# First layer's softmax attention as one loop over units, an embedding with the patches stationary, and another order in the attention over images

## The diff under test

```diff
...
     nc.scalar.drain()
 
 
-def load_stage(nc, core, dram, tok, patches):
+def load_stage(nc, core, dram, tok, patches, shift):
 
 
     with nc.Block() as block:
         @block.sync
         def _(sp):
+            sp.dma_start(tok[:, :, :], dram["tok"]).then_inc(core.patches_in[4].sem, 16)
+            sp.dma_start(shift[:, :], dram["shift"].broadcast_to([P, 2 * D])).then_inc(core.patches_in[5].sem, 16)
+            for g in (1, 3):
+                sp.dma_start(patches[:, g], dram["patches"][g]).then_inc(core.patches_in[g].sem, 16)
             sp.dma_start(core.con[:, :], dram["con"]).then_inc(core.consts_in.sem, 16)
             sp.dma_start(core.bias[:, :], dram["bias"]).then_inc(core.consts_in.sem, 16)
-            for k in range(0, PK, 2):
-                sp.dma_start(tok[:, k, :], dram["tok"][:, k, :]).then_inc(core.patches_in[k].sem, 16)
-                sp.dma_start(patches[:, k], dram["patches"][k]).then_inc(core.patches_in[k].sem, 16)
 
         @block.vector
         def _(dve):
 
         @block.scalar
         def _(act):
-            for k in range(1, PK, 2):
-                act.dma_start(tok[:, k, :], dram["tok"][:, k, :]).then_inc(core.patches_in[k].sem, 16)
-                act.dma_start(patches[:, k], dram["patches"][k]).then_inc(core.patches_in[k].sem, 16)
+            for g in (0, 2):
+                act.dma_start(patches[:, g], dram["patches"][g]).then_inc(core.patches_in[g].sem, 16)
-def tokenizer(nc, core, dram, tok, patches):
...
-            for i in range(IMAGES if made is None else 0):
+            if first is not None:
+                tok, patches, _ = first
+                pe.wait_ge(core.patches_in[4].sem, 16)
+                for j in range(IMAGES // 2):
+                    if j % 2 == 0:
+                        pe.wait_ge(core.patches_in[j // 2].sem, 16)
+                    if j >= RING:
+                        pe.wait_ge(core.h_ready.sem, core.h_ready.value(0, 2 * (j - RING) + 2))
+                    for k in range(PK):
+                        last = nc.tensor.matmul(back[j % RING][:, 0:D], patches[:, j // 2, k, j % 2 * P:(j % 2 + 1) * P], tok[:, k, :],
+                                                start=k == 0, stop=k == PK - 1)
+                    last.then_inc(core.back_ready.sem, 1)
+                pe.wait_ge(core.consts_in.sem, 32)
+            for i in range(IMAGES if made is None and first is None else 0):
                 if i >= RING:
 
                     pe.wait_ge(core.h_ready.sem, core.h_ready.value(0, i - RING + 1))
                 for m in range(DK):
-                    last = nc.tensor.transpose(back[i % RING][0:rows, m * P:(m + 1) * P],
-                                               yT[:, m, i * SEQ:i * SEQ + rows], ident)
+                    last = nc.tensor.transpose(back[i % RING][0:SEQ, m * P:(m + 1) * P],
+                                               yT[:, m, i * SEQ:i * SEQ + SEQ], ident)
                 last.then_inc(core.back_ready.sem, 1)
...
-            if first:
+            if first is not None:
+                shift = first[2]
+                dve.wait_ge(core.patches_in[5].sem, 16)
+                nc.vector.tensor_tensor(shift[:, 0:D], shift[:, 0:D], shift[:, D:2 * D], ALU.add)
+                dve.drain()
                 dve.wait_ge(core.text_in.sem, 16)
             for i in range(0, IMAGES if made is not None else 0, 4):
                 dve.wait_ge(core.made_in[i // 4].sem, 32)
...
             for i in range(IMAGES if made is None else 0):
-                dve.wait_ge(core.back_ready.sem, core.back_ready.value(0, i + 1))
-                if first:
-                    nc.vector.tensor_copy(h[0:rows, i, :], back[i % RING][0:rows, 0:D]).then_inc(core.h_ready.sem, 1)
+                if first is not None:
+                    dve.wait_ge(core.back_ready.sem, core.back_ready.value(0, i // 2 + 1))
+                    half = slice(i % 2 * PATCHES, (i % 2 + 1) * PATCHES)
+                    nc.vector.tensor_tensor(h[0:PATCHES, i, :], back[i // 2 % RING][half, 0:D], shift[half, 0:D],
+                                            ALU.add).then_inc(core.h_ready.sem, 1)
                 else:
+                    dve.wait_ge(core.back_ready.sem, core.back_ready.value(0, i + 1))
                     nc.vector.tensor_tensor(h[:, i, :], back[i % RING][0:SEQ, 0:D], h[:, i, :],
                                             ALU.add).then_inc(core.h_ready.sem, 1)
...
 
             def fill(step):
                 for job in by_step.get(step, ()):
+                    (value_rows if job[0] == "v" else project)(job)
                     if job[0] == "v" and job[2] == 0:
                         gate_logits(job[1])
-                    (value_rows if job[0] == "v" else project)(job)
-                if step in gates_at:
-                    turn_logits(gates_at[step])
 
...
             for n in range(GROUPS):
                 group_scores(n)
                 fill(n)
-                if n >= 1:
-                    group_values(n - 1)
+                if n >= 2:
+                    group_values(n - 2)
+                if n in gates_at:
+                    turn_logits(gates_at[n])
+            group_values(GROUPS - 2)
             group_values(GROUPS - 1)
             fill(GROUPS)
 
...
             def query(job):
                 _, c, m = job
                 dve.wait_ge(S.projected.sem, S.projected.value(0, number[job] + 1))
+                if c >= 2:
+                    dve.wait_ge(S.scored.sem, S.scored.value(0, PER * (c - 1)))
                 nc.vector.tensor_scalar(qT[c][:, m, :], bank(job), bias(core, "q1", m), None, ALU.add
                                         ).then_inc(S.queries_ready.sem, 1)
...
                 for job in by_step.get(n if n == 0 else n - 1, ()):
                     if job[0] == "v" and (n == 0) == (job[1] == 0):
                         value_bias(job)
+                    elif job[0] == "q":
+                        query(job)
+                if n - 1 in gates_at:
+                    gate_norm(gates_at[n - 1])
+                if n >= 1:
+                    normalise(n - 1)
                 if n in gates_at:
                     gate_shift(gates_at[n])
-                    gate_norm(gates_at[n])
-                normalise(n)
+            normalise(GROUPS - 1)
...
                     name, c, m = job
                     if name == "k":
                         keys(job)
-                    elif name == "q" and c > 0:
-                        if c >= 2:
-                            act.wait_ge(S.scored.sem, S.scored.value(0, PER * (c - 1)))
-                        take(job, qT[c][:, m, :], "q1", ACT.Identity, S.queries_ready)
                     elif name == "out":
                         act.wait_ge(S.projected.sem, S.projected.value(0, number[job] + 1))
                         src = bank(job).rearrange("p (s i) -> p s i", i=IMAGES)
...
             evict(-1)
             for n in range(GROUPS):
                 exponents(n)
+                if n - 1 in gates_at:
+                    gate_exponents(gates_at[n - 1])
                 if n == 0:
                     hidden(0)
                 else:
                     evict(n - 1)
+                if n >= 1:
+                    expand(n - 1)
+                if n >= 2:
+                    copy_out(n - 2)
                 if n in gates_at:
                     gate_heads(gates_at[n])
-                    gate_exponents(gates_at[n])
-                expand(n)
                 if n >= 1:
-                    copy_out(n - 1)
                     hidden(n)
+            expand(GROUPS - 1)
+            copy_out(GROUPS - 2)
             copy_out(GROUPS - 1)
             evict(GROUPS)
 
...
     final = out.rearrange("i s d -> s i d")
     with ExitStack() as ctx:
         tok = ctx.enter_context(nc.sbuf_tensor("tok_w", [P, PK, D], F32))
-        patches = ctx.enter_context(nc.sbuf_tensor("patches", [P, PK, 2, BANK], F32))
-        load_stage(nc, core, dram, tok, patches)
-        tokenizer(nc, core, dram, tok, patches)
-    boundary(nc, core, first=True, final=None if stop else final)
+        patches = ctx.enter_context(nc.sbuf_tensor("patches", [P, 4, PK, D], F32))
+        shift = ctx.enter_context(nc.sbuf_tensor("tok_shift", [P, 2 * D], F32))
+        load_stage(nc, core, dram, tok, patches, shift)
+        boundary(nc, core, first=(tok, patches, shift), final=None if stop else final)
     later = []
     stages = []
     for layer in range(4):
         if layer == 1:
             stages.append(lambda ctx: place_attention(nc, core, ctx))
-        elif layer == 3:
+        elif layer == 0 or layer == 3:
             stages.append(lambda ctx, layer=layer: image_attention(nc, core, ctx, layer, dram["xb3"]))
         else:
             stages.append(lambda ctx, layer=layer: attention(nc, core, ctx, layer, dram["xb3"]))
...
 
     g = SIDE // PATCH
     x = f("x").reshape(IMAGES, COLORS, g, PATCH, g, PATCH).transpose(3, 5, 1, 0, 2, 4)
```

(21 more changed lines are left out.)

## The program it belongs to

```python
h = patches @ L0_tok_W.T + b + pos          # 64 rows per image, 768 -> 256
h = concatenate([h, txt], axis=1)           # 16 x 96 x 256
# layer 0: softmax attention within each sequence, 16 heads of 16, keys and values from a latent of 64
x = layernorm(h)
q = x @ Wq + bq; latent = x @ Wl + bl
k = latent @ Wk + bk; v = latent @ Wv + bv
h = h + softmax(q @ k.T / 4) @ v @ Wo + bo
...
# layer 1: softmax attention over the 16 images at each of the 96 places, each head scaled by a gate
o = softmax(q @ k.T / 4) @ v
gate = softmax((relu(x @ W1.T + b1) @ W2.T + b2) @ head_signatures.T)
h = h + (o * gate) @ Wo.T + bo
...
# layer 3: attention within each sequence without softmax (running sums of softplus keys), 16 heads of 16
```

## Where the time went without the edit

| | before |
|---|---|
| median of 3 runs | 1601.9 us (1600.29 to 1602.28) |
| profiled execution, its own time | 1601.94 us |
| its span in the profile | 1600.1 us |
| PE (TensorE) busy | 1159.3 us, 72% |
| DVE (VectorE) busy | 848.1 us, 53% |
| ACT (ScalarE) busy | 536.8 us, 34% |
| POOL (GpSimd) busy | 221.1 us, 14% |
| granted TensorE clock, mean | 0.815 |

### Its profile

How to read it: one execution, slowest core, us unless ns; L and a number is a source line. 1 busy time by engine, 2 the same in 40 slices (tenths; PEclk the granted TensorE clock), 3 DMA queues, 4 the chain that set the end, 5 groups by cost and what they waited for, 6 DMA issues and landing times. The chain is left out here.

```text
span 1600.1 us, 20903 instructions
## 1 busy us (share of the span) xinstructions
PE 1159.3 (72%) x7455; PEld 731.6 (46%) x7455; DVE 848.1 (53%) x1741; ACT 536.8 (34%) x951; POOL 221.1 (14%) x240
## 2 busy tenths in 40 slices
PE   6678775599187758904689889769966886129996
PEld 2345443366144435502446445435533443019995
DVE  1555665455545454766545446450057776327774
ACT  1333442133046644583222332322134332103331
POOL 0210000166110000000012112100000000462222
PEclk9698885699678768956776999969978887559998
DMA  5200004522300000000000000010000000235553
GB/s 172 80 1 0 0 1 153 238 75 79 84 1 1 1 1 1 0 0 0 16 0 1 0 0 0 1 53 22 0 1 1 1 1 2 84 117 145 149 155 77
DMA packets 25619, 68.59 MB, mean 43 GB/s; under 512 B 3776, under 2 KB 17064, under 8 KB 22784
## 3 DMA queue, kind: packets, MB, share of 16 engines
q1 hardware_dynamic: 15184, 46.86, 8.6%
q0 software_dynamic: 8864, 16.18, 4.2%
q10 hardware_dynamic: 1488, 4.45, 0.8%
HBM read 52.18 MB, written 18.32 MB: 44 GB/s over the span
## 5 line engine op out<-in xcount | busy, mean ns | idle before, releaser
L2847 ACT ACTIVATE gelu_out<-ps 128x768 f32<-128x768 f32 x32 | 26.1, 814 | 163.4 <-PE ps L265 154.4
L3027 PE MATMUL ps<-gate_act,downT 128*128 128x384 f32 x96 | 33.4, 512 | 65.5 <-DVE gate_act L3197 65.5
L378 PE MATMUL ps<-con,xn 96*128 96x96 f32 x192 | 32.7, 371 | 58.7 <-DVE xn L439 58.7
L404 DVE TENSOR_TENSOR h<-ps,h 96x256 f32<-96x256 f32 x96 | 37.1, 391 | 66.4 <-PE ps L370 66.4
L727 PEld LDWEIGHTS ps<-vals,weights 96*96 96x96 f32 x512 | 54.5, 189 | 30.1 <-ACTq L1106 10.8
L3019 PE MATMUL ps<-xT,yT 128*128 128x384 f32 x192 | 63.9, 497 | 4.3 <-DVE xT L3122 4.3
L370 PE MATMUL ps<-con,yT 128*96 128x128 f32 (+1 forms) x224 | 49.8, 333 | 22.6 <-DVE h L404 9.4
L727 PE MATMUL ps<-vals,weights 96*96 96x64 f32 x512 | 58.7, 277 | 8.6 <-DVEq L953 8.6
L702 PE MATMUL ps<-con,probs 96*96 96x96 f32 x256 | 34.7, 293 | 37.6 <-ACTq L1120 30.0
L2462 PE MATMUL ps<-expert_raw,x_turned 128*128 x124 | 60.6, 612 | 0.0
L2923 POOL DMA_INDIRECT xb<-late_w,slots x32 | 31.4, 982 | 202.1 <-DVEq L2245 192.6
(11 more groups left out here) (401 smaller groups left out, 2884.3 us busy)
## 6 DMA issues: line engine op xcount, KB each, us to landing
w_raw<-in_moe SPq DMA_DIRECT2D x16, 1024.0 KB, 5.1
expert_raw<-in_moe SPq DMA_DIRECT2D x8, 768.0 KB, 8.6
xb<-zeros POOLq DMA_DIRECT2D x8, 387.0 KB, 6.0
rows_in<-xb SPq DMA_DIRECT2D x8, 387.0 KB, 5.8
late_w<-in_att SPq DMA_DIRECT2D x1, 3072.0 KB, 25.9
rows_back<-made SPq DMA_DIRECT2D x8, 384.0 KB, 7.8
raw_w<-in_raw SPq DMA_DIRECT2D x1, 2304.0 KB, 16.5
expert_w<-in_moe SPq DMA_DIRECT2D x1, 2048.0 KB, 7.6
```

Of the source, the lines that this page charges most:

```text
L378: last = nc.tensor.transpose(forth[i % RING][:, m, :], xn[:, i % XN, m * P:(m + 1) * P], ident[0:SEQ, 0:SEQ])
L3027: last = nc.tensor.matmul(ps[:, 2 * c + m, 0:CT], downT[:, k, m * P:(m + 1) * P], gate[:, k, c * CT:(c + 1) * CT], start=k == 0, stop=k == ...
```

## Timing with the edit

The kernel now needs 3.0% less time.

The changed kernel takes 1553.6 us (median of 4 runs, 1549.7 to 1556.7) against 1601.6 us: 0.970 of the time before, 95% interval 0.9677 to 0.9723, 48 us less. The profiled execution took 1556.7 us, with a span of 1554.9 us.

The account below looks back on a forecast made before the run. Three stages, none held by one engine alone, were taken to lose time to hand-overs and work done in sequence. Gains of 8 + 28 + 15 = 51 us from 1601.9 gave 1551 us, between 1533 and 1573.

Parts of the forecast that it names:

- the embedding: Patch embedding at the kernel's start: transposes and ScalarE's evictions go, VectorE works while TensorE multiplies; gain 8 us.
- the first attention: First layer's attention: 32 units without restarts at each chunk, 4.4 us per unit instead of 6.3; gain 28 us.
- the attention over images: Later lag lets ScalarE expand one group while VectorE makes the next; queries move to VectorE; gain 15 us.
- a pace of 4.4 us per unit: First attention: estimated step per unit in one loop, against 6.3 us before; 28 us less.
- the stretch of 201 us: First attention before the change: 201 us for 32 units, with TensorE busy for 152.
- the projections between a unit's transposes and its values: First attention: projections now stand there, costing an estimated 1.3 us per unit, within the 4.4 us.
- idle time of TensorE that goes: Attention over images: some 15 of TensorE's 24 idle us should go, one more step of draining included.
- the first product, thought to come 1 us later: Embedding: the first product waits for a larger transfer, which may cost 1 us.
- The strongest way to slower: First attention: each unit runs its whole chain before the next, 9.6 us each; stage 100 us longer, kernel about 1680.

## Review

### Why the prediction was right, and where its terms were off

The prediction said 1551 us, as 8 us from the embedding, 28 from the first attention and 15 from the attention over images; 1553.6 us were measured, 48 us less than before. The main cause is the first attention as one loop of 32 units (a unit is half of the heads of one image): with that alone put back the kernel took 1579.3 us, 25.7 us more. Put back alone, the attention over images cost 16.5 us and the embedding 11.5. These add up to 53.7 us. A longer start of the attention over images (4 to 5.5 us, below), which stayed when the embedding or that attention's old order was put back, would bring the sum to 48 to 50, but that is an estimate: the runs of the changed kernel lie up to 7 us apart.

First attention, forecast 28 us, as a pace of 4.4 us per unit for 6.3: right in mechanism. The kernel before restarted its pipeline at each of three changes of chunk, and there VectorE's row maxima, one instruction per unit, lay 19.9 to 21.4 us apart; elsewhere they lay 3.7 us apart on average. In one loop the longest step is 9.3 us and the average 4.6, so 31 steps took 143.4 us for 165.3. By these figures the end of the restarts is worth some 51 us, and the work now put between the units takes some 30 of them back. The pace was a little slower than forecast. The stage's new length came out nearly as implied, 201 - 28 = 173 us for 173.7 measured, but the old one was 196.7 us: the stretch of 201 us in the forecast reaches 4 us into the next stage. The forecast named the projections between a unit's transposes and its values as a cost. That is part of the slower pace: moved behind the values, they let the 31 steps take 137.1 us, for 140.3 to 143.7 in five traces without the move, and the kernel took 1544.5 us. The one spare PSUM bank is another part: where two projections follow each other, the second waits 2.65 us for ScalarE, and one unit takes 9.3 us.

Attention over images, forecast 15 us as idle time of TensorE that goes: right in size for the loop (first scores to the next stage 153.8 to 138.4 us), not borne out in its accounting. From the first scores to the last group TensorE's idle time fell by 4.6 us only, from 31.5 to 26.9; the same products took 10.5 us less, at a granted clock of 0.95 for 0.81. With the old order put back the clock was 0.81 again. That does not make the clock the cause of the gain: in six traces of the new order the clock was 0.88 to 0.95 and TensorE's busy time 73.8 to 77.7 us, and the stretch took 100.7 to 101.6 us in all of them. The forecast added up TensorE's idle time as if its busy time stood still. Which of the changed steps shortens the loop was not tried one by one.

A term was missing: the start of the attention over images, from TensorE's first product there to the first scores, became 5.5 us longer (18.0 us for 12.5; 16.4 to 16.6 in three other traces with the same delay). GpSimd's memsets of two tables now begin 0.04 us before VectorE's first instruction, a cast, where they began 0.26 us after it, and the cast took 5.64 us for 0.48. With the memsets made to wait for VectorE, the first scores came after 12.0 us (1547.2 us, but 1540.6 to 1556.6 in its runs, too wide to price it in the time). Moving only the cast helped less, 15.9 us, since the next instructions were then held for 5.26 us.

Embedding, forecast 8 us: a size too small. The transposes and evictions went, as said; the first product, thought to come 1 us later, came 1.3 us sooner (8.04 for 9.30 us). With the old embedding put back the kernel was 11.5 us slower. The profiled execution shows 8.5 us, and 10.3 to 11.5 in five traces of kernels with the same embedding: in the former TensorE waited 2.13 us for patches, for 0.8 to 1.7 in the five, and then ran its 72 records in 17.49 us, for 15.81.

That the total came within 3 us of the forecast is in part luck: the embedding and the attention over images gave more than forecast, the first attention less, and the lost start of 4 to 5.5 us was not in the sum. The strongest way to slower, a chain of 9.6 us for every unit with no overlap, did not come: the units overlap, at 4.6 us each. About 4 us of the profile's difference lie in stages that the change does not touch, which took 973 to 990 us in eight traces.

### What to carry to other kernels

A loop that restarts its pipeline at each chunk pays for every restart (some 17 us each here, beyond the normal step); work for the next chunk put between the units removes it, and the price is a slower step, which depends on where that work stands. Idle time and busy time of one engine are no separate accounts: here TensorE's busy time differed by 3.9 us between traces whose stretch was the same within 0.9 us. Initialising work on another engine belongs behind the first short instructions of a stage, by a wait and not by luck.

### What the runs showed of the hardware

GpSimd can hold VectorE up when both start at once. Casts and multiplications by a scalar that take 0.5 us or less on VectorE lasted 5.64 us (a cast, in four traces) and 5.26 us (two multiplications together, even on 4 columns) when a GpSimd memset had begun 0.04 to 0.11 us before them. Where GpSimd came 0.26 us later, in the kernel before, the cast took 0.48 us and the shifts behind it 0.9 us, until the first memset's end; where GpSimd waited, 0.48 and 0.28 us. The Trainium skill, SBUF — State Buffer, section "Who interferes with whom", says that the two share a pair of ports, that casts and multiplications by a scalar can need it, and that the one that issues first has it for its whole instruction. The order of the starts in these traces agrees. The hold was longer than one instruction, though: it lasted over four memsets in a row (5.34 us from the first start to the last end), while in two traces VectorE was let through after the first memset: that of the kernel before, and that with the old first attention, where GpSimd also began 0.04 us ahead and the cast took 1.25 us. What decides between the two was not tried.

The mean granted clock of TensorE in the attention over images depended on the order of its work: 0.81 in both traces with the old order, 0.88 to 0.95 in six with the new one, a mixture of the levels 1.2 and 2.4 GHz. TensorE was idle for 31 us of 115 with the old order and for 24 to 27 of 101 with the new one, so the share hardly differs; what raised the clock stays open.
